# A four-layer graph network kernel: the preparation cut in two parts, the adjacency in four transfers, the order lists redrawn

## The edit

The preparation is cut in two. What the first group needs by its `step1` and `step2` stays in front; the weights of layers two and three, the soft row sums and the edge order (`weights`, `soft`, `edges`, `one_hot`, `picked`) are made between the first groups' later stages, and the matrix for the Euler lots (`sums`, `end`) directly behind the norm of the first group. For this the late preparation has scratch of its own (a twin over tiles that are free by then), its loads are three later transfers (`late`, `nv`, `ends`), and it uses banks of the first stream. The one wait for `done` becomes a table of waits (`w_waits`). The adjacency comes in four transfers, each reduced by itself with the absolute maximum in one pass. The diagonal matrix of row factors is made on GpSimd, the row sums on ScalarE, and parts of the weight splits go to GpSimd and ScalarE. All order lists are redrawn, also those of the last groups, and the dummy matmuls of `keep_awake` go away. The diff, cut to its core:

```diff
-            "adj": [(adj_sb, t["adj"].rearrange("(a p) m -> p a m", p=P))],
+            **{f"adj{a}": [(adj_sb[:, a, :], t["adj"][a * P:(a + 1) * P, :])] for a in range(NB)},
...
+            "late": [(w_l2, t["L2_gnn_W"].rearrange("(a p) n -> p a n", p=P)),
+                     (b_l2, t["L2_gnn_b"].partition_broadcast(P)),
+                     (w_late[:, 0, :], t["L3_gnn_W_lin"]), (w_late[:, 1, :], t["L3_gnn_W_val"]),
+                     (w_late[:, 2, :], t["L3_gnn_W_out"])],
+            "nv": [(nv1, t["L2_gnn_node_vec1"].rearrange("(a p) k -> p a k", p=P)),
+                   (nv2, t["L2_gnn_node_vec2"])],
+            "ends": [(ends_row_i, t["L3_gnn_src"].partition_broadcast(P)),
...
-            "tensor": """w.adj w.low w.w0 w.v w.pw0 0.neigh1 w.r2 w.pw1 0.conv1 w.edges 0.pair2 w.pw2 0.neigh2 w.r3 w.rt
-                w.l2_mean w.weights w.picked w.soft w.end 1.neigh1 0.step1 0.t1 1.conv1 0.step2 0.tz.0 0.tz.1
-                0.lot.0 0.tz.2 1.pair2 0.lot.1 0.tz.3 1.neigh2 0.lot.2 0.lot.3 0.giant1 1.step1 1.t1 0.giant2
-                1.step2 1.tz.0 0.t2 1.tz.1 0.l2.0 0.l2.1 0.l2.2 0.l2.3 1.lot.0 1.tz.2 1.lot.1 1.tz.3 1.lot.2 1.lot.3
-                1.giant1 0.gather 0.qv 0.score 1.giant2 0.spread 0.wout 1.t2 0.scatter 1.l2.0 1.l2.1 1.l2.2 1.l2.3
...
+            "tensor": """w.adj w.low w.chk w.v 0.neigh1 w.pw0 w.r2 0.conv1 w.pw1 w.pw2 0.pair2 w.r3 w.rt 0.neigh2 1.neigh1
+                0.step1 0.t1 1.conv1 0.step2 w.end 0.tz.0 1.pair2 0.tz.1 0.lot.0 0.tz.2 w.weights
+                0.lot.1 0.tz.3 w.soft 1.neigh2 0.lot.2 0.lot.3 1.step1 w.edges 0.giant1 1.t1
+                w.picked 0.giant2 1.step2 1.tz.0 1.tz.1 1.lot.0 0.t2 1.tz.2 0.l2.0 0.l2.1 0.l2.2
+                0.l2.3 1.lot.1 1.tz.3 1.lot.2 1.lot.3 1.giant1 0.gather 0.qv 0.score 1.giant2
+                0.spread 0.wout 1.t2 0.scatter 1.l2.0 1.l2.1 1.l2.2 1.l2.3 2.neigh1 2.conv1 2.pair2
...
-            "vector": """w.adj w.low w.w0 w.v w.lmat w.pw0 0.t0 0.neigh1 w.r2 w.pw1 w.edges 0.pair2 w.pw2 0.neigh2 w.r3 w.rt
-                w.one_hot w.q w.weights w.picked w.soft w.end 0.norm.0 1.t0 1.neigh1 0.step1 0.t1 0.step2 0.tz.0
-                0.tz.1 0.lot.0 0.tz.2 1.pair2 0.lot.1 0.tz.3 1.neigh2 0.lot.2 0.lot.3 1.norm.0 0.giant1 1.step1 1.t1
...
+            "vector": """w.adj w.low w.chk w.w0 w.v w.lmat w.pw0 0.t0 0.neigh1 w.r2 w.pw1 w.pw2 0.pair2 w.r3 w.rt 0.neigh2
+                0.norm.0 w.sums 1.t0 1.neigh1 0.step1 0.t1 0.step2 w.end 0.tz.0 1.pair2 0.tz.1
+                0.lot.0 0.tz.2 w.weights 0.lot.1 0.tz.3 w.soft 1.neigh2 0.lot.2 1.norm.0 0.lot.3
+                w.edges w.one_hot 1.step1 0.giant1 w.picked 1.t1 0.giant2 1.step2 1.tz.0 0.norm.1
+                1.tz.1 1.lot.0 0.t2 1.tz.2 0.l2.0 0.l2.1 0.l2.2 0.l2.3 1.lot.1 1.tz.3 0.norm.2
...
+            "gpsimd": """w.adj 0.x0 w.sv 0.neigh1 0.conv1 1.x0 0.stats.0 0.split1 1.neigh1 0.split2 1.conv1 w.l2sum w.weights
+                w.edges 1.stats.0 1.split1 w.one_hot 0.split3 1.split2 0.stats.1 0.stats.2 0.x3
...
+            "sync": """w.v w.end w.soft w.edges 0.x3 0.qv 0.norm.3 1.x3 1.qv 1.norm.3 2.x3 3.x3 2.norm.3 3.norm.3""",
...
+            for a in range(NB):
+                load_weights(f"adj{a}")
...
+            def w_end():
+                sync.wait_ge(w_pe_done, after(w_pe_steps, 0, "q_t", LOTS - 1))
+                load_weights("late")
+
+            def w_soft():
+                sync.wait_ge(w_pe_done, after(w_pe_steps, 0, "g_t"))
+                sync.wait_ge(w_pool_done, after(w_pool_steps, 0, "v_lo"))
+                load_weights("nv")
+
+            def w_edges():
+                sync.wait_ge(w_act_done, after(w_act_steps, 0, "t_sum", NB - 1))
+                load_weights("ends")
...
+            def w_adj():
+                gp.wait_ge(w_dve_done, after(w_dve_steps, 0, "r_inv"))
+                for a in range(NB):
+                    g.tensor_scalar(r_diag[:, a * P:(a + 1) * P], ident[:, :], r[:, a:a + 1], None,
+                                    ALU.mult).then_inc(w_pool_done, 1)
...
+            def w_l2sum():
+                gp.wait_ge(loaded["late"], 16 * len(loads["late"]))
+                link(g.tensor_tensor(w_sum[:, 0, :], w_l2[:, 0, :], ident[:, :], ALU.add))
+                link(g.tensor_tensor(w_sum[:, 1:3, :], w_l2[:, 1:3, :], w_l2[:, 3:5, :], ALU.add))
+                g.tensor_copy(w_sum[:, 3:5, :], w_l2[:, 5:7, :]).then_inc(w_pool_done, 1)
...
+            def w_rowsum():
+                for a in range(NB):
+                    ac.wait_ge(w_act_done, after(w_act_steps, 0, "row_sum", a - 1) if a > 0 else
+                               after(w_act_steps, 0, "low_sum", NB - 1))
+                    copy(rest_abs, adj_sb[:, a, :], accum_out=row_sum[:, a:a + 1]).then_inc(w_act_done, 1)
...
-                for a in range(NB):
+                ac.wait_ge(w_pe_done, after(w_pe_steps, 0, "nv1_t"))
+                copy(nv1_t, bank[0][0][0:RANK, :]).then_inc(w_act_done, 1)
+                for a in range(NB):
+                    mine = soft[a % 2]
                     ac.wait_ge(w_dve_done, after(w_dve_steps, 0, "rowmax", a))
-                    A.activation(soft, soft, ACT.Exp, bias=tmp_b[:, a:a + 1],
+                    A.activation(mine, mine, ACT.Exp, bias=tmp_b[:, a:a + 1],
                                  accum_out=tmp_c[:, a:a + 1]).then_inc(w_act_done, 1)
+                    ac.wait_ge(w_dve_done, after(w_dve_steps, 0, "recip", a))
+                    copy(mine, mine, scale=tmp_a[:, a:a + 1],
+                         accum_out=t_sum[:, a:a + 1]).then_inc(w_act_done, 1)
...
-                dv.wait_ge(loaded["adj"], 16)
-                link(v.tensor_reduce(r, adj_sb, AX, ALU.max))
-                link(v.tensor_reduce(tmp_b, adj_sb, AX, ALU.min))
-                link(v.scalar_tensor_tensor(r, tmp_b, -1.0, r, ALU.mult, ALU.max))
+                nonlocal n
+                for a in range(NB):
+                    dv.wait_ge(loaded[f"adj{a}"], 16)
+                    v.tensor_reduce(r[:, a:a + 1], adj_sb[:, a, :], AX, ALU.max,
+                                    apply_absolute_value=True).then_inc(dve_chain, 1)
+                n += NB
+                dv.wait_ge(dve_chain, n)
                 link(v.tensor_scalar(r, r, 1e-30, None, ALU.max))
-                link(v.reciprocal(r_inv, r))
+                v.reciprocal(r_inv, r).then_inc(w_dve_done, 1)
+                dv.wait_ge(w_dve_done, after(w_dve_steps, 0, "r_inv"))
                 for a in range(NB):
                     v.tensor_scalar(b_hi[:, a, :], adj_sb[:, a, :], r_inv[:, a:a + 1], None,
                                     ALU.mult).then_inc(w_dve_done, 1)
-                dv.wait_ge(w_pool_done, after(w_pool_steps, 0, "const"))
-                for a in range(NB):
-                    link(v.tensor_scalar(r_diag[:, a * P:(a + 1) * P], ident[:, :], r[:, a:a + 1], None, ALU.mult))
-                v.tensor_scalar(neg_r, r, -1.0, None, ALU.mult).then_inc(w_dve_done, 1)
+                link(v.tensor_scalar(neg_r, r, -1.0, None, ALU.mult))
...
                     link(v.scalar_tensor_tensor(adj_rows[:, e, :], node_row, src_col[:, e, 1:2], adj_rows[:, e, :],
-                                                ALU.is_equal, ALU.mult))
-                link(v.tensor_reduce(picked, adj_rows, AX, ALU.add))
-                v.memset(tmp_c, 0.0).then_inc(w_dve_done, 1)
+                                                ALU.is_equal, ALU.mult, accum_out=picked[:, e:e + 1]))
...
-            awake = {("wout", 1, 0): (1, 30), ("gather", 1, 1): (1, 22), ("spread", 1, 1): (0, 20),
-                     ("gather", 0, 1): (1, 26)}
-
-            def keep_awake(turn, s, stage):
-
-                free, n = awake.get((stage, turn, s), (0, 0))
-                if n == 0:
-                    return
-                if free == 1:
-                    pt.wait_ge(act_done[1], after(act_steps, turn, "l2", 2 * NB * GB - 1))
-                else:
-                    pt.wait_ge(dve_done[0], after(dve_steps, turn, "y3", NB - 1))
-                for _ in range(n):
-                    T.matmul(bank[free][0][:, :], BTH[:, 0, 0:P], BTH[:, 0, :], start=True, stop=True)
+            w_waits = {
+                (0, "tz1", 0): ((w_dve_done, w_dve_steps, "q_lo", LOTS - 1),),
+                (0, "lot1", 2): ((w_dve_done, w_dve_steps, "g_lo", 0), (w_act_done, w_act_steps, "w_out", 0)),
+                (0, "lot2", 0): ((w_dve_done, w_dve_steps, "rowmax", NB - 1),),
+                (0, "giant1", 0): ((w_dve_done, w_dve_steps, "r_lo", NB - 1),),
+                (0, "giant1", 3): ((w_dve_done, w_dve_steps, "src_col", 0),),
+                (0, "giant2", 3): ((w_dve_done, w_dve_steps, "log_in", 0),),
+                (0, "l2", 0): ((w_pool_done, w_pool_steps, "v_lo", 0),),
+                (0, "score", 0): ((w_act_done, w_act_steps, "log", 0), (w_pool_done, w_pool_steps, "a_pad", 0)),
+                (0, "scatter", 0): ((w_pool_done, w_pool_steps, "one_hot", 0),),
```

(113 more changed lines are left out.)

269 lines of the change are left out of this document (123 added, 146 removed).

## The program it belongs to

```python
x = _layernorm(x + L0(x, adj))   # h = relu(x@w1_loop + adj@(x@w1_neigh) + b1); same with w2; (x + h) / 2
x = _layernorm(x + L1(x, adj))   # h = x@fc_in_w.T + fc_in_b; then 8 Euler steps:
                                 # f = sigmoid(alpha)/2 * (adj@h - h) + h@w_eff - h + x0; h += f/8
x = _layernorm(x + L2(x, adj, adj))  # x, and x scaled by row sums of adj, adj and of
                                 # softmax(relu(node_vec1@node_vec2)) (orders 1 and 2), concatenated, @ W + b
x = _layernorm(x + L3(x, adj))   # attention over 256 edges: x@W_lin.T and x@W_val.T gathered by src and dst,
                                 # e = a . leaky_relu(q[src] + q[dst]) + log(adj[src, dst] + 1e-8),
                                 # softmax over the edges of one src, weighted sum of values, @ W_out.T
```

## Baseline

| | before |
|---|---|
| time, median | 713.28 us |
| span of the profiled execution | 710.8 us |
| PE (TensorE matmul) busy | 597.3 us, 84% |
| DVE (VectorE) busy | 484.9 us, 68% |
| ACT (ScalarE) busy | 332.7 us, 47% |
| POOL (GpSimd) busy | 222.1 us, 31% |
| chain that ended last | PE 58%, DVE 29%, ACT 5%, issue 3%, POOL 3% |

### One profiled run, no edit

The page is one execution under the profiler, slowest core; times in us unless marked ns, Lnnn a source line. Parts: engine busy times, 40 slices in busy tenths (PEclk is TensorE's granted clock), DMA queues, the critical chain, the costliest instruction groups (busy, mean ns, idle before and its releaser), DMA issues.

```text
span 710.8 us, 9380 instructions
## 1 busy us (share of the span) xinstructions
PE 597.3 (84%) x3040; PEld 504.7 (71%) x3040; DVE 484.9 (68%) x1283; ACT 332.7 (47%) x785; POOL 222.1 (31%) x212
## 2 busy tenths in 40 slices
PE   3497924899999998997895879899999998789783
PEld 2376711678888798976885757798887997678662
DVE  6786896735654686368998789636538475489775
ACT  2655152465255394342774254663543663155241
POOL 4222260371025401232265433350552014212402
PEclk9797965899999999998998999999999999889996
DMA  7400020000000000310220310300000003000322
GB/s 223 94 1 1 1 89 0 0 1 1 1 1 1 0 2 1 119 60 0 60 60 0 119 60 10 93 19 1 1 1 1 1 1 119 1 0 4 117 60 59
DMA packets 28503, 24.61 MB, mean 35 GB/s; under 512 B 3739, under 2 KB 22683, under 8 KB 28453
## 3 DMA queue, kind: packets, MB, share of 16 engines
q1 hardware_dynamic: 27012, 19.25, 9.0%
q0 software_dynamic: 1440, 4.72, 2.2%
HBM read 15.58 MB, written 8.39 MB: 34 GB/s over the span
## 4 chain that ended last, share of the span: by engine, by line
PE 58%; DVE 29%; ACT 5%; issue 3%; POOL 3%; DMA 1%; DVEq 0%; ACTq 0%; POOLq 0%
PE bank L1341 30%; PE bank L1636 12%; DVE stats L1153 6%; PE bank L1553 5%; PE bank L1552 4%; POOL ZL L583 2%; PE bank L1528 2%; PE bank L1540 2%; ACT ZH L656 2%; DVE XF L1248 1%; DVE SV L1061 1%; DVE ZL L1125 1%; PE bank L1609 1%; DVE XF L1207 1%; DVE XF L1202 1%
## 5 line engine op out<-in xcount | busy, mean ns | idle before, releaser
L606 POOL TENSOR_TENSOR small<-small,minus_half 128x8 f32<-128x8 f32 x32 | 55.0, 1718 | 277.7 <-DVE small L1146 277.7
L583 POOL TENSOR_TENSOR ZL<-XF,ZH 128x512 fp32r<-128x512 f32 x64 | 85.3, 1364 | 131.2 <-ACT ZH L656 131.2
L656 ACT ACTIVATE ZH<-bank 128x128 fp32r<-128x128 f32 (+1 forms) x112 | 35.7, 322 | 110.8 <-PE bank L1341 110.2
L868 ACT ACTIVATE XF<-XF,small 128x128 f32<-128x128 f32 x128 | 51.7, 486 | 63.3 <-POOL small L608 50.0
L1125 DVE TENSOR_TENSOR ZL<-bank,ZH 128x128 fp32r<-128x128 f32 (+1 forms) x112 | 37.5, 345 | 63.1 <-ACT XF L656 48.4
L1341 PE MATMUL bank<-QH,YR 128*128 128x384 f32 x256 | 75.6, 336 | 0.0
L1553 PE MATMUL bank<-ZL,BTH 128*128 128x512 f32 x192 | 70.1, 396 | 0.0
L1552 PE MATMUL bank<-ZH,BTH 128*128 128x512 f32 x144 | 57.5, 399 | 2.8 <-POOL ZL L583 2.2
L1153 DVE BATCH_NORM_STATS2 stats<-XF 128x6 f32<-128x128 f32 x256 | 55.9, 281 | 2.2
L1636 PE MATMUL bank<-ZH,RH 128*128 128x512 f32 x128 | 51.6, 403 | 3.2 <-POOL ZL L583 2.7
L1636 PE MATMUL bank<-ZH,RL 128*128 128x512 f32 x128 | 51.3, 401 | 0.0
(11 more groups left out here) (285 smaller groups left out, 1562.8 us busy)
## 6 DMA issues: line engine op xcount, KB each, us to landing
XF<-in_x SPq DMA_DIRECT2D x16, 256.0 KB, 5.1
XT<-in_xT SPq DMA_DIRECT2D x16, 256.0 KB, 3.9
x_rows<-XF SPq DMA_DIRECT2D x16, 256.0 KB, 2.3
out_x<-XF SPq DMA_DIRECT2D x16, 256.0 KB, 2.7
XF<-in_adj SPq DMA_DIRECT2D x1, 1024.0 KB, 5.5
Q<-in_L_gnn_W SPq DMA_DIRECT2D x1, 448.0 KB
Z<-x_rows,ends_at POOLq DMA_INDIRECT x16, 3.5
Q<-in_L_gnn_w_neigh SPq DMA_DIRECT2D x2, 64.0 KB, 4.4
```

Source lines behind the costliest of these rows:

```text
L583: g.tensor_tensor(lo, whole, raw(hi), ALU.subtract).then_inc(pool_done[s], 1)
L606: g.tensor_tensor(sm[:, 6, :], sm[:, 5, :], minus_half[:, :], ALU.pow).then_inc(pool_done[s], 1)
L656: return A.activation(out_, in_, ACT.Copy, **more)
L868: A.activation(to[s][:, a, b, :], src[s][:, a, b, :], ACT.Identity, bias=sm[:, 0, at_c:at_c + 1], scale=sm[:, 6, at_c:at_c + 1]).then_inc( ...
```

## On the chip

Faster: a run takes 2.5% less time than it did.

| | before | after |
|---|---|---|
| time, median | 713.41 us (713.22 to 714.86, 4 runs) | 695.63 us (695.14 to 696.94, 4 runs) |
| ratio | | 0.9753, 95% interval 0.9735 to 0.977 |
| span of the profiled execution | 710.8 us | 693.9 us |
| PE busy | 597.3 us | 578.9 us |
| DVE / ACT / POOL busy | 484.9 / 332.7 / 222.1 us | 470.1 / 340.2 / 230.7 us |

The change makes the kernel 17.8 us faster. The slices of the profile after (17.3 us each) show where: the front has no slice of 2 to 4 tenths after the first any more, the clock there is near full, but the last five slices are, taken together, emptier and at a lower clock than those of before.

What follows compares the result with a forecast made beforehand. The prediction took the matmul queue as the bound almost everywhere except in the preparation. 45 us taken from the front less about 20 us given back made about 25 us net, so 688 us, range 673 to 701 us.

Steps and rivals of the forecast that it cites:

- The front: Preparation ahead of the first group's Euler steps: the change was to take 45 us from it in all.
- PE's idle time in the chain: Preparation between 88 and 132 us: about 25 us of idle matmul queue was to go.
- the matmuls moved out of it then run at full clock: Matmuls leaving the preparation, where the granted clock was 0.57: some 7 us gained by running at full clock.
- the wait for the edge order: Preparation: 4.5 us of PE's waiting for the edge order was to go.
- 4 of the start: Kernel start: about 4 us saved as the second reduction (2.29 us) and the diagonal matrices leave DVE.
- 4 of handovers: From the start up to the second power: an estimated 4 us of handovers saved.
- their 10 us at full clock: Moved matmuls in their later place, where PE has no room: a cost of some 10 us.
- the part of the Euler sums that isn't covered: DVE before the first group's step: uncovered sums add to the cost; the 21 later pieces alone take 4.94 us.
- What the late pieces give back: Cost side of the forecast: matmuls, Euler sums, waits and lower clock, about 20 us together.
- 5 of waits: Later stages: PE waiting for the late loads, softmax and edges, an estimated cost of 5 us.
- the missing dummy matmuls: Where the dummy matmuls go away: a lower clock costing 2 us.
- The other side: Late chains hold up PE, last groups slow without dummies: kernel near 718 us; chance of slower by over 0.2%: 0.04.

## Afterwards

### Why the prediction held, and which terms were off

**The main cause.** The kernel became 17.8 us faster (713.4 to 695.6 us, ratio 0.9753) because most of the preparation that the first group doesn't need yet no longer stands between the third power of the Euler operator and the first Euler step. There VectorE built weights, row sums and edge lists one after the other while the matmul queue waited: PE spent 41.8 us in this chain, from 90.2 to 132.0 us of the span, and was busy for 16.7 of them, at a granted clock of 0.55. The first group's second Euler step now comes 48.1 us earlier. With the same pieces put back ahead of the first step, all else as changed, the first step falls back by 59.9 us and the kernel takes 736.1 us. So in this arrangement the four transfers, the pieces moved to other engines and the new lists don't carry the gain by themselves.

They have a share in it all the same. At the end of the first weight products of L0, ahead of every late piece, the lead is 11.2 us (55.3 against 44.2 us), from the shorter start and shorter handovers. The remaining 36.9 of the 48.1 us come from taking the late pieces out, and 26.5 are paid for making them later: by the traces the move nets some 10 us and the shorter start some 11. No run has the shorter start alone on the kernel before, so this division is read from the traces and not shown by an experiment.

**The front: near in the number, by errors that cancel.** The prediction took 45 us out of the front: 25 of PE's idle time in the chain, 7 because the matmuls moved out of it then run at full clock, 4.5 of the wait for the edge order, 4 of the start and 4 of handovers. The traces show 48.1 us. The terms that can be read by themselves are sound or small: the first matmul starts at 8.0 us instead of 12.2, with handovers the start gives 11.2 us where the prediction had 8, and the edge order's removal brings the lead to 17.2 us, 6.0 more where the prediction had 4.5. But the sum has a slip. The 7 us are already what the moved matmuls gain by the faster clock; the prediction then took their 10 us at full clock off again on the other side, which counts them twice. 25, 7 and 10 together are 42 us, and 41.8 us is what PE spent in the chain. So the lead on PE reaches 61.3 us where the second group's first product starts, and about 12 of it are lost by the end of the first Euler step: 6.3 us of waiting for the first group's own norm and split, which used to run beside the chain; 2.1 us because the products of the step run partly at half clock (9.7 us instead of 7.6); and 3.9 us of waiting for VectorE's pass of the step, which stands behind the Euler sums. For this the prediction had only the part of the Euler sums that isn't covered, about 3 us. That 45 and 48.1 lie so near is luck.

**What the late pieces give back: too small.** The prediction put 20 us on this side: 10 of matmuls at full clock, 5 of waits, about 3 for the Euler sums on VectorE and 2 for the missing dummy matmuls. Between the first group's second Euler step and the end of its L1, where the first two terms belong, 26.5 of the 48.1 us were gone instead of 15 (2.7 of them in a wait that the redrawn order brings, not a late piece). The mis-sized step is "at full clock". The Euler matrix (4.9 us) and the weights (1.7 us) do run at full clock in the new place, but the softmax's four products of ten rows take 6.0 us, most of it at half clock, and the stage behind them 10.3 us instead of 7.6; behind a wait of 2.7 us a later stage also runs partly at half clock, 9.5 us. Without the soft row sums the first group's L1 ends 11.5 us earlier (about 5 us at the end of the kernel), where the prediction's way of counting gives 4 to 5.

**The last stages: the step that failed.** The prediction gave 2 us for the dummy matmuls (products whose result nobody reads, there to keep PE busy) and nothing for the redrawn lists of the last groups. The lead fell from 26.7 us at the end of the fourth group's L1 to 16.9 at the end. With the last stages in their old order and with their dummies, and the new front, the kernel takes 688.74 us, 23.5 us less than the kernel before: so the front and the middle are worth 23.5 us, where the forecast had 27 without its 2 us for the dummies, and the new last stages cost 6 to 7. The mechanism: in the attention layer of the last two groups PE waits for VectorE's edge softmax, the granted clock falls to half, and each short stage behind a wait takes twice as long (transposes of the gather 3.65 us against 1.94, spread of the heads 3.78 against 1.99, output products 3.78 against 2.05). The dummies filled just those waits. Put into the redrawn order alone they cost 13 us, since at two of their three places no wait of their length is left (0 and 2.3 us for 9.1 and 5.3 us of dummies); the old order without them takes 694.3 us, which is not clear of the change's 695.6.

**The other side** that the prediction named, PE standing through every late chain with the kernel near 718 us, did not come about: the longest waits of PE for late pieces are 0.7 us in the softmax and 2.7 us for the picked edges, where the same chains in front of the step show 6.0 to 14.4.

**The sum.** 48.1 from the front, less 26.5 given back, plus 5.1 gained in the middle (21.6 us of lead at the first group's end of L1, 26.7 at the fourth's), less 9.8 in the last stages, is 16.9 us, the difference of the two profiled spans. The 5.1 us had no term in the prediction; the redrawn lists and 26 dummy matmuls fewer lie in that stretch, and no run tells them apart. The forecast of 25 us came as near to the 17.8 as it did because the 10 us counted twice and the gain of the middle made up for part of costs that were put too small: about 12 us instead of 3 ahead of the first step's end, 26.5 instead of 15 behind the second, 9.8 instead of 2 at the end.

### What to carry to other kernels

Preparation that only a later stage needs belongs between stages that keep the matmul engine full, where it cost 19.5 us here by the end of the kernel, against the 59.9 that it cost ahead of the first step; count for each piece not only its matmuls at full clock but also its thin products at half clock and the stage behind it. Count a moved piece on one side only: if its idle time and its clock are booked as gain, its matmuls are not a further cost. Look, too, at what ran unseen beside the chain that goes away, as the first group's norm did here: it stands on the path afterwards. Dummy matmuls and the order of the queue are one design: before removing either, look which waits the dummies fill, and what the stages right behind those waits take at half clock.

### What the runs showed of the hardware

**The clock fell where PE shows no idle time.** While the products that use 10 of 128 rows run, the records show PE busy 5.00 of 5.00 us, and the granted clock falls from 1.00 (2.4 GHz) to 0.52, then stays at 0.50 (1.2 GHz) well into the next stage of full matmuls; with the soft row sums left out it stays at 1.00 in the same stretch. Whether the few rows or the short waits just ahead of them (0.60 and 0.72 us) lower it was not separated. Waits did not always do it: a wait of 2.66 us ahead of the second group's first Euler step was followed by 0.50 in the kernel after, while the same wait, and one of 2.69 us, left the clock at 1.00 in the kernel without the soft row sums.

**VectorE stands behind GpSimd.** The Euler sums are 28 equal VectorE instructions on 128x128 float32 with two inputs in SBUF, the chip's on-chip memory. While GpSimd subtracts, four of them take 5.11 us; the other 17 of the last 21 are done 4.06 us later. Timeline of DVE from 83.5 to 88.4 us, kernel after, then windows of it (the first window also counts the end of the instruction before the four, the second that of the fourth):

```profile
83.45 5.11 DVE L1109 SCALAR_TENSOR_TENSOR SV<-XF,SV 128x128 f32<-128x128 f32 x4
```
```profile
83.40:88.40 5.00, 3.71 (x9) 2.81 (x9) 4.96 (x5) 3.66 (x7) 5.00 (x4) 0.50 0.00 0
88.40:92.60 4.20, 4.20 (x18) 3.34 (x17) 4.03 (x18) 0.00 (x0) 0.01 (x1) 0.91 0.00 0
```

So one such instruction takes 0.28 us alone and 1.28 us on average beside GpSimd, whose own subtractions take 1.36 us each on average over the kernel: one waits for one. The prediction had read the 21 later pieces as 4.94 us, from the trace of before; after the change the same 21 take 9.17 us, as the first group's split on GpSimd now falls beside them. Before, that split fell beside the first seven, which took 4.70 us; all 28 take 9.7 us before and 10.7 after. The Trainium skill says in "SBUF — State Buffer", section "SBUF: two separate sides", that VectorE instructions with two SBUF inputs and GpSimd instructions that read SBUF take turns on a shared pair of ports, each for a whole instruction; the trace agrees, with 0.28 against 1.28 us; a GpSimd instruction held up by these sums is not seen here.
